# Routed expert slots: the order of the last normalisation and of three small powers on VectorE and GpSimd

**Profile.** The page is one execution under the profiler, slowest core; times in us unless marked ns, Lnnn a source line. Parts: engine busy times, 40 slices in busy tenths (PEclk is TensorE's granted clock), DMA queues, the critical chain, the costliest instruction groups (busy, mean ns, idle before and its releaser), DMA issues. The chain is left out here.

```text
span 1646.0 us, 30021 instructions
## 1 busy us (share of the span) xinstructions
PE 1479.2 (90%) x9760; PEld 1114.0 (68%) x9761; DVE 1182.6 (72%) x2546; ACT 789.0 (48%) x2100; POOL 426.3 (26%) x523
## 2 busy tenths in 40 slices
PE   7999989999999969999916888499999999889997
PEld 4666679899898856677613444266666777678886
DVE  5888854545545568888733766499999999857777
ACT  5677731221212237777502333367767777633331
POOL 2222131101011012222244777234522222100000
PEclk9999989999999989999957999699999999989999
DMA  5420010100000040000032121200000100000000
GB/s 181 133 109 16 1 43 22 36 3 29 22 25 13 0 204 8 11 11 11 14 125 75 54 64 45 111 15 20 27 22 25 29 21 16 2 1 14 1 14 26
DMA packets 37252, 65.81 MB, mean 40 GB/s; under 512 B 8068, under 2 KB 26501, under 8 KB 36364
## 3 DMA queue, kind: packets, MB, share of 16 engines
q1 hardware_dynamic: 33164, 51.82, 9.5%
q0 software_dynamic: 3968, 12.48, 2.0%
HBM read 45.54 MB, written 19.66 MB: 40 GB/s over the span
## 5 line engine op out<-in xcount | busy, mean ns | idle before, releaser
L588 ACT ACTIVATE probs<-bank,negmax 128x128 f32<-128x128 f32 x1024 | 289.2, 386 | 76.2 <-DVE negmax L754 76.2
L798 POOL TENSOR_TENSOR qlow<-qk,qhigh 128x512 fp32r<-128x512 f32 x64 | 82.0, 1281 | 510.6 <-ACT qhigh L635 510.6
L998 ACT ACTIVATE hid_high<-bank 128x512 fp32r<-128x512 f32 x128 | 76.7, 599 | 273.8 <-PE bank L953 273.8
L1028 DVE SCALAR_TENSOR_TENSOR hid_low<-bank,hid_high 128x512 fp32r<-128x512 f32 x128 | 87.7, 689 | 140.3 <-ACT hid_high L998 137.8
L754 DVE TENSOR_REDUCE negmax<-bank 128x4 f32<-128x512 f32 x256 | 171.1, 683 | 15.8 <-PE bank L562 15.7
L750 DVE COPY probsT<-bank 128x512 f32<-128x512 f32 x256 | 169.6, 684 | 14.1 <-PE bank L447 12.3
L447 PE MATMUL bank<-ident,probs 128*128 128x128 f32 x1024 | 150.3, 280 | 0.0
L967 PE MATMUL bank<-wb_high,hid_high 128*128 128x256 f32 x512 | 144.3, 282 | 0.0
L969 PE MATMUL bank<-wb_high,hid_low 128*128 128x256 f32 x512 | 144.2, 282 | 0.0
L968 PE MATMUL bank<-wb_low,hid_high 128*128 128x256 f32 x512 | 144.0, 281 | 0.0
L561 PE MATMUL bank<-kdiag,qhT 128*128 128x512 f32 x256 | 130.2, 509 | 1.3 <-ACT probs L588 1.2
(11 more groups left out here) (273 smaller groups left out, 3438.9 us busy)
## 6 DMA issues: line engine op xcount, KB each, us to landing
routed_dram<-fill POOLq DMA_DIRECT2D x1, 5934.0 KB, 21.0
t_row<-routed_dram SPq DMA_DIRECT2D x23, 258.0 KB
w_raw<-in_wa SPq DMA_DIRECT2D x8, 512.0 KB, 3.2
w_raw<-in_wb SPq DMA_DIRECT2D x8, 512.0 KB, 3.2
wa<-in_wa SPq DMA_DIRECT2D x1, 4096.0 KB, 12.2
wb<-in_wb SPq DMA_DIRECT2D x1, 4096.0 KB, 22.4
x<-x_dram SPq DMA_DIRECT2D x32, 128.0 KB, 2.0
wqkv<-in_wqkv SPq DMA_DIRECT2D x1, 2304.0 KB, 8.3
```

The lines of the kernel that those rows point to most:

```text
L588: ins = act.activation(probs[g][:, r, :], SB[g % 2][:, r * P:(r + 1) * P], ACT.Exp, bias=negmax[:, g, r:r + 1])
```

**Old kernel.**

| what | value |
|---|---|
| time, median of 3 runs | 1645.96 us (1643.52 to 1647.15) |
| time of the profiled execution | 1647.79 us |
| its span | 1646.0 us |
| PE busy | 1479.2 us (90%) |
| DVE (VectorE) busy | 1182.6 us (72%) |
| ACT (ScalarE) busy | 789.0 us (48%) |
| POOL (GpSimd) busy | 426.3 us (26%) |
| from 896 to 1025 us, a stretch of 129 us | PE 109.29, DVE 91.16, ACT 50.88, POOL 93.94 us busy, PE clock 0.99 |

**Computes.**

```python
def _ln(x, g, b, eps=1e-05):
    m = x.mean(-1, keepdims=True)
    v = ((x - m) ** 2).mean(-1, keepdims=True)
    return (x - m) / jnp.sqrt(v + eps) * g + b
...
def expert(W1, B1, G, Bt, W2, B2, rsc):
    hh = xr @ W1 + B1
    hh = jax.nn.gelu(_ln(hh, G, Bt), approximate=False)
    return (hh @ W2 + B2) * rsc + xr
...
moe = sel * jnp.sum(wts, axis=-1, keepdims=True)
return _ln(x + moe.reshape(b, s, d), n2_g, n2_b)
```

**Patch.** On VectorE the normalisation `z` of the oldest slot moves from ahead of the residual chain of slot c to the end of the step. On GpSimd `rs3` moves ahead of the wide operation `xpb`, and `rs2` moves from behind the scatter to a place ahead of it. GpSimd's order in a step was rs1, w1, xw, xpb, rs3, scatter, rs2; it becomes rs1, w1, xw, rs3, xpb, rs2, scatter. No operation is added or removed.

```diff
--- before.py
+++ after.py
@@ -1283,13 +1283,17 @@
                             pool.wait_ge(t_w1, n + 1)
                             pool.sem_inc(passed, 1)
                             pool.tensor_scalar(xw[:], x1r, w1[:], None, ALU.mult).then_inc(t_xb, 1)
-                            wait(pool, t_end, n * 5 - 3)
-                            pool.tensor_tensor(xpb[:], rowt[i][:, D:2 * D], n2b[:], ALU.add).then_inc(t_xb, 1)
                         if d:
                             n, i, turn = d
                             pool.wait_ge(t_end, n * 5 + 5)
                             wait(pool, t_z, n)
                             pool.tensor_tensor(rs3[:], var3[:], minus_half[:, 0:1], ALU.pow).then_inc(t_rs3, 1)
+                        if c:
+                            n, i, turn = c
+                            wait(pool, t_end, n * 5 - 3)
+                            pool.tensor_tensor(xpb[:], rowt[i][:, D:2 * D], n2b[:], ALU.add).then_inc(t_xb, 1)
+                            pool.wait_ge(t_y, n * 6 + (Y_C + 6))
+                            pool.tensor_tensor(rs2[:], var2[:], minus_half[:, 0:1], ALU.pow).then_inc(t_rs2, 1)
                         if d:
 
                             n, i, turn = d
@@ -1298,10 +1302,6 @@
                             pool.indirect_dma_start(out=x3_rows[:, :], out_offset=bass.IndirectOffsetOnAxis(
                                 ap=token[i][:, 0:1], axis=0), in_=z[i % 2][:], in_offset=None,
                                 bounds_check=TOK - 1, oob_is_err=False).then_inc(t_sent[i], 16)
-                        if c:
-                            n, i, turn = c
-                            pool.wait_ge(t_y, n * 6 + (Y_C + 6))
-                            pool.tensor_tensor(rs2[:], var2[:], minus_half[:, 0:1], ALU.pow).then_inc(t_rs2, 1)
 
                     steps(pool, step)
                     for i in range(4):
@@ -1419,11 +1419,6 @@
                             dve.tensor_copy(token[i][:], rowt[i][:].bitcast(U32)[:, 2 * D + 1:2 * D + 2]).then_inc(t_y, 1)
                             dve.tensor_tensor(rw[:], rowt[i][:, 2 * D:2 * D + 1], part[i][:, 2 * HC:2 * HC + 1], ALU.mult).then_inc(t_y, 1)
                             middle = chain(t_y, n * 6, Y_C + 2)
-                        if d:
-                            n, m, turn = d
-                            dve.wait_ge(t_rs3, n + 1)
-                            wait(dve, t_sent[(m - 2) % 4], (turn + (1 if m >= 2 else 0)) * 16)
-                            dve.tensor_scalar(z[m % 2][:], w3[:], mv3[:, 0:1], rs3[:], ALU.subtract, ALU.mult).then_inc(t_z, 1)
                         if c:
                             n, i, turn = c
                             dve.wait_ge(t_o_made, n + 1)
@@ -1433,6 +1428,11 @@
                             middle(lambda: dve.bn_stats(st2[:], res[:]))
                             middle(lambda: aggregate(mv2, st2))
                             middle(lambda: dve.tensor_scalar(var2[:], mv2[:, 1:2], EPS, None, ALU.add))
+                        if d:
+                            n, m, turn = d
+                            dve.wait_ge(t_rs3, n + 1)
+                            wait(dve, t_sent[(m - 2) % 4], (turn + (1 if m >= 2 else 0)) * 16)
+                            dve.tensor_scalar(z[m % 2][:], w3[:], mv3[:, 0:1], rs3[:], ALU.subtract, ALU.mult).then_inc(t_z, 1)
 
                     steps(dve, step)
             scope.close()
```

**Estimate beforehand.** The prediction took a ring over GpSimd and VectorE to set each routed step: 6.46 us before, 6.1 to 6.3 after, saving 0.2 to 0.35 us in each of 22 steps, 4 to 8 us. It forecast 1640 us, range 1634 to 1647.

**Effect.** Run time went down by 0.96%.

| | before | after |
|---|---|---|
| median of 4 runs | 1646.49 us (1643.52 to 1647.15) | 1629.94 us (1627.04 to 1633.66) |
| profiled execution | 1647.79 us, span 1646.0 us | 1633.66 us, span 1631.8 us |
| ratio | | 0.9904, 95% interval 0.988 to 0.9929 |

What follows compares the result with a forecast made beforehand.

Steps and rivals of the forecast that it cites:

- The direction and the ring: Routed slots: faster by over 0.2% given 0.68; xpb and the rs3 wait leave the GpSimd-VectorE cycle, z and scatter come last.
- the size of the new ring: Routed slots, one step from rs1 through residual chain and scatter to the next rs1: 6.1 to 6.3 us.
- rs1 to xw's end: GpSimd's first part of the new step, taken as 2.21 us; rs1, 0.84 us, might get shorter.
- xw's end to the end of var2: VectorE's residual chain in the new step, priced at 1.53 us.
- end of var2 to the scatter's start: New step: either z (0.45 us) or the power rs2 (0.62 us), then 0.85 us ahead of the scatter.
- scatter and hand-over: GpSimd's scatter, behind which the next rs1 stands, priced at 1.07 us.
- the lower form: New step summed through z, 0.45 us, ahead of the scatter's 0.85 us wait: 6.1 us.
- upper form: New step summed through the power rs2, 0.62 us, ahead of the scatter's 0.85 us wait: 6.3 us.
- The base: Old step of the 23 routed slots, from z write starts: 142.2 / 22 = 6.46 us.
- the ends of the stage hardly do: Start and end of the routed stage: claimed hardly to change; no size given.
- The strongest way to the other side: Scatter wait counted from rs2's end, xw and powers stretched: 6.7 us a step, 1651 us; slower by over 0.2% given 0.10.
- TensorE's floor: TensorE's own time per routed step, some 0.8 us to spare waiting for a load: estimated 5.8 us.

**Why the prediction was wrong: right mechanism, a ring priced too long, a tail left out.**

**The main cause of the gain.** Before, each step of the routed slots was one ring over GpSimd and VectorE: rs1, w1, xw, xpb, rs3, z, residual chain, next statistics, rs1. VectorE idled 23.4 us in 19 steps ahead of z, waiting for rs3. GpSimd's own path, z, scatter, rs2, rs1, was as long: in the step read rs2 and the next statistics both ended at 957.46, and rs1 began at 957.55. An order that shortens only one of the two paths leaves the other. Afterwards the ring is rs1, w1, xw, residual chain, z, scatter, rs1: 5.88 us in the step read, 5.79 us in the mean against 6.46, over 22 intervals 14.9 us. It takes both halves. With z moved last alone the kernel took 1656.85 us, with GpSimd's order alone 1647.55 us, both against 1646, and with both halves 1629.94 us. Of GpSimd's two moves the one that counts is rs2 ahead of the scatter: with it put back the kernel took 1648.27 us, and with rs3 put back behind xpb 1629.58 us, the same as with the full change. (Where rs2 stands behind the scatter, rs3 ahead of xpb does count: 1648.27 us with it, 1656.85 us without.)

**The direction and the ring: right.** It was forecast that xpb and the wait for rs3 leave the ring, that the scatter enters it ahead of rs1, and that VectorE stalls a little at the shift. The trace shows all three: the wait at z is gone, the shift waits 10.2 us in 20 steps for rs1, and with the scatter taken out of the ring (issued one step later) the kernel took 1623.94 us at 5.50 us a step.

**The term that failed: the size of the new ring, 6.1 to 6.3 us.** Term by term, from the step read:

| term | forecast us | measured us |
|---|---|---|
| rs1 to xw's end | 2.21 | 1.97 |
| xw's end to the end of var2 | 1.53 | 1.60 |
| end of var2 to the scatter's start | 1.30 (through z) or 1.47 (through rs2) | 1.22 |
| scatter and hand-over | 1.07 | 1.09 |
| sum | 6.11 or 6.28 | 5.88 |

Two things made it too long. First, rs1 was priced at the 0.84 us that it took in the old step, where it started at 957.55 beside VectorE's ng (957.49 to 957.97); now it starts at 947.92, when w3 is about to end, and takes 0.58. The forecast named this as a possibility and left it out of the sum. This one term is 0.24 us, all by which the lower form is too long; the small differences of the other three cancel (res began 0.14 us behind xw's end where 0.07 was taken). Second, its upper form let the 0.85 us ahead of the scatter begin only at the end of rs2. It begins at z's end and passes beside rs2: rs2 ended at 952.24 and the scatter started at 952.71, 0.47 later and 0.87 behind z's end. Where z was done long before, with GpSimd's order changed alone, only 0.25 us lay between rs2 and the scatter. Had the sum used 5.88, the mean before of 6.46 would have given 22 x 0.58 = 12.8 us.

**The base was a mean too low for the sum.** 6.46 us is the mean of all 22 intervals, the short ones of the draining end among them. The first 19 intervals between scatters took 124.1 us, 6.53 each, and after the change 112.5 us, 5.92 each: 11.6 us won there.

**The step that failed beside it: "the ends of the stage hardly do" change.** The last three intervals between scatters went from 18.1 to 14.7 us, 3.4 us, where the forecast of 0.2 to 0.35 each would be about 1. The last interval alone went from 5.71 to 3.60. From the start of the last slot's rs2 to the last scatter it is much the same, 4.62 us before and 4.74 after; but before, rs2 first waited for the scatter of the slot ahead (1.09 us), and now it goes first and that scatter starts 1.14 us behind it. With rs2 put back behind the scatter the last interval was 5.71 us again. TensorE's last product took 3.77 us before (at the low clock) and 1.99 after, but that is not the cause: before, it ended at 1030.11, and res, which reads it, began at 1032.70.

**The start of the stage.** In the profiled pair the first scatter came 2.1 us later after the change (899.28 against 897.18), mostly for reasons that are not the order's. The stage began 0.6 us later (rs1 of the first slot at 883.75 against 883.13). From there to the third rs1 it took 10.52 us instead of 9.25, 1.3 us more, as TensorE's first product of the second slot took 3.78 us at the low clock instead of 1.98. With z last alone and with rs2 put back, where that product took 1.98 us, this stretch was 9.25 us too. Only the last 0.2 us (third rs1 to the first scatter, 5.01 against 4.80) come from z's later place. Sum: 11.6 + 3.4 - 0.2 = 14.8 us by the order; less 0.6 and 1.3 it is 12.9 us at the last scatter, of 14.2 us between the two profiled spans.

**The strongest way to the other side: did not come.** It was forecast as 6.7 us a step and 1651 us, if the wait ahead of the scatter counted in full from the end of rs2 and VectorE's work stretched xw and the powers. xw took 0.94 us as before. rs2 did stretch, to 0.67 us where it began 0.14 us behind z, but it ended within the 0.87 us that the scatter starts behind z in any case, and so cost nothing. A step nearly as long came another way: with rs2 put back behind the scatter it was 6.53 us.

**TensorE's floor.** It was estimated at 5.8 us from its 0.8 us wait for a load, and the measured 5.79 looks like it, by chance. With a quarter of the second product left out the kernel took 1630.42 us, no less, and with the scatter later the step fell to 5.50 us with all of TensorE's work in it.

**What stays open.** The medians differ by 16.6 us with an interval of 11.7 to 19.8 us (0.9904, 0.988 to 0.9929, of 1646.49). In the profiled pair the order accounts for 14.8 us within the stage. The 1.3 us that the spans differ by beyond the 12.9 at the last scatter arise behind the stage and have no cause shown, nor is it shown in how many of the timed executions that product ran at the low clock. rs2 ahead of the scatter without z last, and rs3 in its old place, was not run.

**What to carry to other kernels.**

When a pipelined loop spans two in-order engines, write down its ring in both orders, each operation once, and take out of the new order what it does not need; then ask which operation comes to stand between the last result and the first of the next step. Taking VectorE's wait out of the way paid nothing here as long as one 0.56 us power on the other engine stood behind a 1.06 us scatter (1648.27 us with it there, 1629.94 us with it ahead). Where two paths through the ring are equally long, the moves that shorten them have to be tried as a pair, for each alone measured as slower or as no change. Price an operation by a row in which its neighbours are those of the new order, and price the draining end of a short loop (23 slots) by itself. Before the difference of two profiled executions is given to a change, look whether TensorE's clock was the same in both at the stage's start: here it was not, and it hid 1.3 us.

**What the runs showed of the hardware.**

**Some operations of GpSimd and VectorE hold each other up.** Beside GpSimd's xpb (128x256, two tiles in SBUF), VectorE's rw (128x1, two inputs in SBUF) took 0.64 us instead of 0.15 and ended 0.02 us after xpb, and z (128x256, one wide input in SBUF) took 0.81 us instead of 0.41 and ended 0.16 us after it. res (128x256, one input in PSUM, one in SBUF) took 0.48 us beside xpb and 0.48 us elsewhere. It goes the other way too: rs2, begun 0.14 us behind z, took 0.67 us instead of 0.55 to 0.58. In the kernel after, rs1 (947.92) took 0.58 us; w3 had begun first and still ran for 0.08 us:

```profile
947.52 0.48 DVE L1406 SCALAR_TENSOR_TENSOR t_w<-t_ng,t_rs,t_xpb 128x256 f32<-128x256 f32 x1
```

With the scatter one step later rs1 began inside ng and took 0.72 us:

```profile
951.19 0.47 DVE L1413 SCALAR_TENSOR_TENSOR t_ng<-t_res,t_mv,n2g 128x256 f32<-128x256 f32 x1
...
951.35 0.72 POOL L1275 TENSOR_TENSOR t_rs<-t_var,minus_half 128x1 f32<-128x1 f32 x1 [0.23 <-DVE t_var L1408]
```

With z last alone, rs1 began 0.05 us ahead of ng and took 0.54 us, and ng, which began inside it, took 0.48 us as elsewhere. That holds for all 40 times that ng began inside rs1 in the eight traces (0.48 to 0.49 us), and rw, begun 128 times inside xw, took its 0.15 us in 127 of them.

The Trainium skill, "SBUF — State Buffer", section "Who interferes with whom", says that a VectorE instruction with two SBUF inputs contends with a GpSimd instruction that reads SBUF, that one with a single SBUF input outside the two-port modes does not, and that the one which issues first holds the pair for the whole instruction. The traces agree for rw and res beside xpb, and for rs1 begun inside ng. They differ for ng begun inside rs1 and for rw inside xw: each has two SBUF inputs and the other engine's operation reads SBUF, yet neither was held. z was held beside xpb, and no run shows whether it ran in a two-port mode. No run here isolates the contention by itself; with rs2 behind the scatter, though, putting rs3 ahead of xpb, which takes xpb away from rw, took the kernel from 1656.85 to 1648.27 us.

**The scatter costs GpSimd 1.06 us and a lead of 0.87 us that is mostly hidden.** From z's end to the scatter's start it is 0.87 us wherever GpSimd waits for z, the last step included, where VectorE does nothing beside it (GpSimd idle for 1.31 us, of which z takes 0.41). With z long done, the scatter started 0.25 us or 0.18 us after GpSimd's operation before it. rs2, which ended 0.40 us into this lead (952.24, z's end at 951.84), cost nothing there. The Trainium skill, "DMA: Bandwidth & Descriptors", section "SWDGE vs HWDGE vs iDMA", has GpSimd compute the descriptors of the DMAs that it issues, indirect ones too; the trace agrees in so far as each scatter shows as 1.06 us of GpSimd's own time.
